# Two-lane audio kernel, last stage: routed attention recast in row quarters, with a table that places two clips

### What is the reference?

```python
def _L1_ffn_ref(hidden_states, ...):          # last stage; its input is also layer-normed once more ahead of it
    normed = _ln(hidden_states, g1, b1)
    scores = sigmoid(einsum('bld,d->bl', normed, Wr) + br)
    k = max(1, int(round(0.15 * l)))          # 37 of 249 tokens, those with the lowest scores
    _, idx = top_k(-scores, k)
    attn_mask = zeros((b, l), bool).at[arange(b)[:, None], idx].set(True)
    q, kk, v = ((normed @ W + b).reshape(b, l, 12, 16) for W, b in ((Wq, bq), (Wk, bk), (Wv, bv)))
    logits = einsum('blhd,bmhd->bhlm', q, kk) / sqrt(16)
    probs = softmax(logits, axis=-1)
    attn_out = einsum('bhlm,bmhd->blhd', probs, v).reshape(b, l, d) @ Wo + bo
    w = scores / (sum(scores, axis=1, keepdims=True) + 1e-06)
    pooled = einsum('bl,bld->bd', w, normed)
    mix_out = (normed + scores[..., None] * pooled[:, None, :]) @ Wm + bm
    h = hidden_states + where(attn_mask[..., None], attn_out, mix_out)
    n2 = _ln(h, g2, b2)
    return h + gelu(n2 @ W1 + bf1, approximate=False) @ W2 + bf2    # 768 hidden
# and around it: h = h + _L1_ffn_ref(_layernorm(h), ...)
```

### What does the change do?

The table `ROUTED_AT` with `lanes_timed` gives the order of steps on each engine, the second lane half a period behind the first; the table orders the program, and semaphores still say when a step may run. The keys stay packed, four heads in the four row quarters of a tile, and each head's product uses its 32 rows of query and key. Scores are made twice: by query, for the row maxima, and, after the negated maxima have been turned and added to a spare row of the queries (the keys hold ones there), by key, so that one exponential over all heads gives what is needed for the weighted sum. The sums of the exponentials come out of a column of ones in the values. Biases come from a row of the weights against a row of ones. The two layer norms take their two roots in one GpSimd step; scale and shift of the last norm are put into the copy on ScalarE; two sums move to GpSimd. Each lane has tiles of its own for xt, xm and x2. PE and ScalarE wait for all weights ahead of the first step.

```diff
+ROUTED_PERIOD = 90.0
+ROUTED_AT = {
+    "READ": 0.00, "RSTD": 1.24, "NORM": 1.64, "HB": 2.32, "ZS": 3.12, "TR": 3.41, "EZ": 3.62,
+    "RANKS": 4.04, "RK": 8.21, "XT": 12.20, "K": 17.12, "SEL": 22.62, "MX": 24.57, "SELM": 24.57,
+    "XSEL": 25.22, "KE": 26.33, "V": 27.25, "Q": 27.49, "VE": 27.95, "QE": 33.75, "S0": 34.60,
+    "M0": 35.18, "S1": 37.72, "M1": 38.98, "SH": 42.06, "QA": 42.24, "T": 42.35, "E": 43.35, "W": 44.11,
+    "HSB": 45.21, "CR": 49.40, "TK": 49.74, "CX": 49.94, "CT": 53.31, "CTXT": 55.21, "MT": 58.99,
+    "BACK": 62.03, "MXT": 65.49, "ASEL": 65.60, "MERGE": 65.78, "H1": 72.63, "RSTD2": 73.58,
+    "N3": 73.98, "T2": 74.38, "X2": 74.65, "UP0": 80.02, "H1B": 80.05, "GELU0": 80.82, "UP1": 80.82,
+    "GELU1": 81.62, "UP2": 87.04, "GELU2": 87.84, "DN": 88.24, "OUT": 93.30,
+}
...
+def both_tiles(row):
+    return bass.AP(row.tensor, row.offset, [list(row.ap[0]), [0, 2], list(row.ap[1])])
...
+def pe_turn(pe, first, out, src, eye):
+    return pe.matmul(out, src, eye, start=True, stop=True) if first else pe.transpose(out, src, eye)
...
+                if i == "HB":
+                    pool.wait_ge(l.pair_in, it + 1)
+                    if not_first(it):
+                        pool.wait_ge(l.h1_in, it)
+                    pool.tensor_tensor(l.hb[:], l.h[:], both_tiles(vec[0:HT, BF2, :]), ALU.add).then_inc(l.hb_in, 1)
...
+                if i == "H1B":
+                    pool.wait_ge(l.n2_in, it + 1)
+                    pool.wait_ge(l.hb_in, it + 1)
+                    pool.tensor_tensor(l.h1[:], l.h1[:], l.hb[:], ALU.add).then_inc(l.h1_in, 1)
...
+                if i == "K":
+                    pe.wait_ge(l.xt_in, it + 1)
+                    if not_first(it):
+                        pe.wait_ge(l.o_in, it)
+                    pe_project_slots(pe, l, wk, BANKS_RK, range(NG)).then_inc(l.k_out, 1)
...
-                u = i - SCORES
-                if 0 <= u < UNITS:
-                    if u == 0:
-                        pe.wait_ge(l.q_in, it + 1)
-                        pe.wait_ge(l.k_in, it + 1)
-                        pe.wait_ge(l.v_in, it + 1)
-                    elif u > 1:
-                        pe.wait_ge(l.eq_in, it * UNITS + u - 1)
-                    for g, hq, h in heads_of(u):
-                        last = pe.matmul(l.ps[0:ROUTED, hq, 0:TP], l.q[:, g, :], l.kpad[:, h, :],
-                                         start=True, stop=True)
...
+                if i == "S0":
+                    pe.wait_ge(l.q_in, it + 1)
+                    pe.wait_ge(l.k_in, it + 1)
+                    pe.wait_ge(l.v_in, it + 1)
+                    for g in range(2):
+                        for hq in range(HG):
+                            rows = slice(SLOT * hq, SLOT * (hq + 1))
+                            last = pe.matmul(l.ps[0:ROUTED, hq, g * TP:(g + 1) * TP], l.q[rows, g, :], l.k[rows, g, :],
+                                             start=True, stop=True, skip_group_check=True)
                     last.then_inc(l.s_out, 1)
+                if i == "S1":
+                    pe.wait_ge(l.s_max, it * 2 + 1)
+                    for hq in range(HG):
+                        rows = slice(SLOT * hq, SLOT * (hq + 1))
+                        last = pe.matmul(l.ps[0:ROUTED, hq, 0:TP], l.q[rows, 2, :], l.k[rows, 2, :], start=True, stop=True,
+                                         skip_group_check=True)
+                    last.then_inc(l.s_out, 1)
+                if i == "SH":
+                    pe.wait_ge(l.s_max, it * 2 + 2)
+                    for g in range(NG):
+                        last = pe_turn(pe, g == 0, l.ps[:, 0, g * ROUTED:(g + 1) * ROUTED],
+                                       l.shift[:, g, :, :].rearrange("r q s -> r (q s)"), ident[0:ROUTED, 0:ROUTED])
+                    last.then_inc(l.shift_t, 1)
-                if i == TURNED:
-                    pe.wait_ge(l.eq_in, it * UNITS + UNITS)
-                    for t in range(2):
-                        for h in range(HEADS):
-                            o = l.ps[0:HT, 1 + t, h * ROUTED:(h + 1) * ROUTED]
-                            src, eye = l.eq[:, h, t * HT:(t + 1) * HT], ident[0:ROUTED, 0:ROUTED]
-                            if t == h == 0:
-                                pe.matmul(o, src, eye, start=True, stop=True)
-                            else:
-                                last = pe.transpose(o, src, eye)
+                if i == "T":
+                    pe.wait_ge(l.q_shifted, it + 1)
+                    for g in range(NG):
+                        for t in range(2):
+                            for hq in range(HG):
+                                rows, at = slice(SLOT * hq, SLOT * (hq + 1)), (2 * g + t) * ROUTED
+                                last = pe.matmul(l.ps[0:HT, hq, at:at + ROUTED], l.k[rows, g, t * HT:(t + 1) * HT],
+                                                 l.q[rows, g, :], start=True, stop=True, skip_group_check=True)
                     last.then_inc(l.e_out, 1)
...
-                if i == ROWS:
-                    pe.wait_ge(l.den_in, it + 1)
-                    for h in range(HEADS):
-                        at = SLOT * (h % HG)
-                        last = pe.matmul(l.ps[at:at + SLOT, 0, h // HG * ROUTED:(h // HG + 1) * ROUTED],
-                                         l.den[:, h:h + 1].to_broadcast([HT, SLOT]), ident[0:HT, 0:ROUTED],
-                                         start=True, stop=True, skip_group_check=True)
-                    last.then_inc(l.den_out, 1)
...
+                if i == "TK":
+                    pe.wait_ge(l.craw_in, it + 1)
+                    for g in range(NG):
+                        last = pe_turn(pe, g == 0, l.ps[0:ROUTED, 1, g * P:(g + 1) * P], l.craw[:, g * ROUTED:(g + 1) * ROUTED],
+                                       ident[:])
+                    last.then_inc(l.tokens_out, 1)
+                if i == "CT":
+                    pe.wait_ge(l.ctx_in, it + 1)
+                    for c, n in enumerate(CT):
+                        last = pe_turn(pe, c == 0, l.ps[0:n, 0, c * ROUTED:(c + 1) * ROUTED], l.ctx[:, c * CW:c * CW + n],
+                                       ident[0:ROUTED, 0:ROUTED])
+                    last.then_inc(l.ctx_t, 1)
...
-            lanes_ahead(pe, L, stages, count, TRANSPOSE, DOWN)
+            lanes_timed(pe, L, stages, ROUTED_AT, ROUTED_PERIOD)
...
                     act.wait_ge(l.k_out, it + 1)
-                    act_keys(act, l, kb, BANKS_RK).then_inc(l.k_in, 1)
+                    act.activation(l.k[:, 0:2, :], l.ps[:, 2, 0:2 * TP].rearrange("p (g i) -> p g i", g=2), ACT.Copy)
+                    act.activation(l.k[:, 2, :], l.ps[:, 3, 0:TP], ACT.Copy).then_inc(l.k_in, 1)
...
-                    act.wait_ge(l.s_max, it * UNITS + u + 1)
-                    for g, hq, h in heads_of(u):
-                        last = act.activation(l.eq[:, h, 0:TOK], l.ps[0:ROUTED, hq, 0:TOK], ACT.Exp,
-                                              bias=l.neg[:, h:h + 1], accum_out=l.den[0:ROUTED, h:h + 1])
-                    last.then_inc(l.eq_in, 1)
...
+                if i == "E":
                     act.wait_ge(l.e_out, it + 1)
-                    act.activation(l.e[:].rearrange("p t h r -> p t (h r)"), l.ps[0:HT, 1:3, 0:HEADS * ROUTED],
-                                   ACT.Copy).then_inc(l.e_in, 1)
+                    act.activation(l.e[:], l.ps[0:HT, 0:HG, 0:NG * 2 * ROUTED], ACT.Exp).then_inc(l.e_in, 1)
...
+                    chain.link(dve.tensor_scalar(l.pair[:, 0, :], l.lnmv[:, :, 1], LN_EPS, None, ALU.add))
+                    chain.link(dve.reciprocal(l.inv[:], l.pair[:, 0, :]))
+                    chain.link(dve.tensor_tensor(l.inv[:], l.inv[:], l.lnmv[:, :, 1], ALU.mult))
+                    dve.tensor_scalar(l.pair[:, 1, :], l.inv[:], LN_EPS, None, ALU.add).then_inc(l.pair_in, 1)
...
+                if i == "NORM":
+                    dve.wait_ge(l.root_in, it + 1)
+                    if not_first(it):
+                        dve.wait_ge(l.sel_out, it)
+                    chain = linked(l.norm_chain, 2, it, l)
+                    for t in range(2):
+                        last = dve.tensor_scalar(l.hs[:, t, :], l.h[:, t, :], l.lnmv[:, t, 0:1], l.root[:, 0, t:t + 1],
+                                                 ALU.subtract, ALU.mult)
+                    chain.link(last)
+                    for t in range(2):
+                        last = dve.scalar_tensor_tensor(l.nm[:, t, 0:C], l.hs[:, t, :], l.root[:, 1, t:t + 1], row(G1),
+                                                        ALU.mult, ALU.mult)
+                    chain.link(last)
...
+                if i == "M0":
+                    dve.wait_ge(l.s_out, it * 2 + 1)
+                    src = l.ps[0:ROUTED, 0:HG, 0:2 * TP].rearrange("r q (g j) -> r g q j", g=2)[:, :, :, 0:TOK]
```

(135 more changed lines are left out.)

354 lines of the change are left out of this document (156 added, 198 removed).

### What did one profiled run look like?

How to read it: one execution, slowest core, us unless ns; L and a number is a source line. 1 busy time by engine, 2 the same in 40 slices (tenths; PEclk the granted TensorE clock), 3 DMA queues, 4 the chain that set the end, 5 groups by cost and what they waited for, 6 DMA issues and landing times. The chain is left out here.

```text
span 2947.5 us, 50797 instructions
## 1 busy us (share of the span) xinstructions
PE 2542.3 (86%) x19864; PEld 1655.4 (56%) x19864; DVE 1585.7 (54%) x4271; ACT 1383.4 (47%) x2308; POOL 181.3 (6%) x261
## 2 busy tenths in 40 slices
PE   6999999999984999966899999999974888898888
PEld 2444444444443666644566666665643766676776
DVE  4656666666654555545445544544435545456552
ACT  5777777787751333333242424242322434454343
POOL 0000000000000000011000000000000000000000
PEclk9999999999996999987799999999996877788787
DMA  0000000000000000000000000000001000000000
GB/s 30 5 3 3 5 3 5 3 3 3 0 0 17 1 1 0 0 12 26 1 2 2 2 2 2 2 2 2 2 2 65 6 3 2 5 5 5 5 5 6
DMA packets 12681, 18.18 MB, mean 6 GB/s; under 512 B 2187, under 2 KB 10976, under 8 KB 12384
## 3 DMA queue, kind: packets, MB, share of 16 engines
q1 hardware_dynamic: 12512, 15.84, 1.7%
HBM read 12.78 MB, written 3.06 MB: 5 GB/s over the span
## 5 line engine op out<-in xcount | busy, mean ns | idle before, releaser
L510 PE MATMUL tok_psum<-tok_h,tok_cw 128*128 128x500 f32 (+2 forms) x1504 | 681.6, 599 | 13.3 <-ACT tok_h L458 13.0
L510 PEld LDWEIGHTS tok_psum<-tok_h,tok_cw 128*128 128x128 f32 x1504 | 287.5, 198 | 308.5 <-issue 281.7
L610 DVE BATCH_NORM_STATS2 tok_stats<-tok_psum 128x6 f32<-128x500 f32 (+3 forms) x544 | 329.0, 640 | 185.1 <-PE tok_psum L510 116.1
L433 ACT ACTIVATE tok_h<-tok_psum,tok_vecs 128x500 f32<-128x500 f32 (+2 forms) x544 | 325.5, 646 | 156.8 <-DVE tok_stats L610 155.8
L458 ACT ACTIVATE tok_h<-tok_h,tok_aff 128x1000 f32<-128x1000 f32 (+4 forms) x272 | 304.5, 1152 | 62.2 <-DVE tok_aff L629 61.4
L2007 ACT ACTIVATE sink_row<-sink_psum 128x250 f32<-128x250 f32 x96 | 36.5, 380 | 366.4 <-PE sink_psum L1770 366.4
L772 DVE TENSOR_REDUCE att_shift<-att_psum 125x8 f32<-125x1992 f32 x48 | 107.2, 2234 | 111.9 <-PE att_psum L745 111.9
L1796 DVE TENSOR_REDUCE sink_shift<-sink_psum 125x8 f32<-125x1992 f32 x48 | 106.3, 2215 | 89.3 <-PE sink_psum L745 89.3
L745 PE MATMUL sink_psum<-sink_k,sink_q 32*125 32x250 f32 x1536 | 117.7, 426 | 41.6 <-DVE sink_shift L1796 14.6
L1770 PE MATMUL sink_psum<-sink_kt,sink_b 125*32 125x250 f32 (+1 forms) x2304 | 136.6, 385 | 11.8 <-DVE sink_b L2085 7.2
L776 ACT ACTIVATE att_e<-att_psum 125x2000 f32<-125x2000 f32 x48 | 88.2, 1837 | 119.3 <-PE att_psum L755 119.3
(11 more groups left out here) (365 smaller groups left out, 4224.5 us busy)
## 6 DMA issues: line engine op xcount, KB each, us to landing
tok_x<-in_x SPq DMA_DIRECT2D x16, 157.4 KB
out_h<-rout_o SPq DMA_DIRECT2D x16, 93.8 KB
out_h<-rout_o SPq DMA_DIRECT2D x16, 93.0 KB
rout_vec<-in_r_rows SPq DMA_DIRECT2D x1, 1344.0 KB
tok_cw<-in_cw SPq DMA_DIRECT2D x1, 896.0 KB
rout_w<-in_r_w SPq DMA_DIRECT2D x1, 768.0 KB, 7.7
sink_vec<-in_s_rows SPq DMA_DIRECT2D x1, 576.0 KB, 5.2
rout_w<-in_r_w SPq DMA_DIRECT2D x1, 576.0 KB, 9.8
```

The lines of the kernel that those rows point to most:

```text
L433: act.activation(dst, src, ACT.Identity, bias=vecs[:, layer, 0:1]).then_inc(l.evac[layer], 1)
L510: last = pe.matmul(to[:, 0:inside * HT], cw[:, 3 * (layer - 1) + t, :], src[:, first:first + stride * (inside - 1) + 1:stride, :], start=( ...
L610: dve.bn_stats(l.stats[layer][:, k, :], bank(l, layer, k)[:, 0:real]).then_inc(l.seen[layer], 1)
```

### What were the times without the change?

| | before |
|---|---|
| time, median of 3 | 2950.02 us (2946.92 to 2952.68) |
| profiled execution: its time, its span | 2949.24 us, 2947.5 us |
| mean granted TensorE clock, whole span | 0.904 |
| PE busy | 2542.3 us (86%) |
| DVE busy | 1585.7 us (54%) |
| ACT busy | 1383.4 us (47%) |

### What happened to the run time?

The edit saved 6.9% of the run time.

The changed kernel takes 2745.77 us (2741.34 to 2749.91, 4 runs) against 2948.47 us of the kernel before beside it: ratio 0.931, 95% interval 0.9292 to 0.9329. The prediction was 2783 us, range 2740 to 2845.

What follows compares the result with a forecast made beforehand. TensorE was taken to bound the routed turn in part, with steps both lanes take together as the rest. 8.8 + 4 - 2 + 7 + 5 = 22.8 us a turn, 182 in eight, less 15: 2950 - 167 = 2783 us, range 2740 to 2845.

Steps and rivals of the forecast that it cites:

- Row-quarter scores: Routed stage, first scores on TensorE: 48 records in row quarters make 3.7 us instead of 12.5, minus 8.8 us a turn.
- making them a second time: Routed stage: second scores by key replace the turns of the exponentials (8.0 us) at about half their cost, minus 4 us.
- 2 us of small turns: Routed stage, TensorE: the new small turns of shifts and context add about 2 us a turn.
- the work term: TensorE's shortened work in a routed turn: 8.8 us from first scores plus 4 from second scores, less 2 for small turns.
- 7 of 10.7 us of idle time: Routed turn: with lanes half a turn apart and fewer key copies, 7 of TensorE's 10.7 us idle come back.
- A higher clock: Routed stage, TensorE: denser work should bring a higher clock than 0.73 to 0.81, put at 5 us a turn.
- The key copies: Routed stage, ScalarE: 24 key copies become four, counted within the 7 us of idle time expected back.
- Edges: 15 us: Second lane starts and ends half a turn later, and TensorE waits for all weights first: 15 us charged to the kernel.
- The slower side: Fixed table puts one lane's step ahead of the other's ready work: 90 us a turn, about 3005 us; slower chance 0.03.

### Why was the prediction right, and which terms were off?

The forecast was that a turn of two clips loses 22.8 us and the kernel 167 us; the turn lost 27.9 us (86.0 to 58.1) and the kernel 203 us, to 2745.8 us, inside the stated range of 2740 to 2845 and near its lower end. Direction and mechanism held. The sizes were off, one of them by a factor of two, and as work came out smaller and clock and idle time larger, part of the error cancelled.

**The main cause.** The cheaper attention and the half-turn offset work together, and together they keep TensorE fed at full clock: its idle time a turn fell from 11.4 to 2.3 us and its granted clock rose from 0.81 to 0.97. With the new arithmetic but both lanes at the same step, the kernel took 2858.3 us, 94 us less than the kernel before beside it, where the whole change gave 203. With the old arithmetic and the lanes apart, one order took 3166.9 us (slower by 7.3%) and a better placed one 2934.8 us. The offset is worth 113 us on the new arithmetic, and new orders with it gave 17 us or less in the two tried on the old. The new arithmetic has more parts than the attention (biases out of the matmuls, wider copies on ScalarE, sums moved to GpSimd), and what those give was not taken apart.

**An estimate of the split**, worked out from busy time times mean clock, which puts TensorE's work of a turn at full clock at 74.6 x 0.81 = 60.4 us before and 55.8 x 0.97 = 54.1 us after: idle time gives 9.1 us; less work gives 6.3 / 0.81 = 7.8 us; the clock gives the rest of the 27.9 us, 11.0. Taken the other way round, the clock first, the work gives 6.3 / 0.97 = 6.5 us and the clock 12.3.

- *Row-quarter scores take 8.8 us off a turn, and making them a second time costs half as much as the turns of the exponentials (4 us saved); 2 us of small turns are added.* The first scores went from 12.5 to 3.4 us, 9.1 off. The turns of the exponentials cost 8.9 us, not 8.0: the forecast left out the first product of each clip, which stands on a line of its own. They became 3.05 us of second scores, 5.9 off. The small turns of shifts, sums and context cost 3.4 us, and 1.0 us for the row sums went: 2.4 added. Giving the first scores all 128 rows again cost 7.7 us a turn, 6.9 where the clock stayed up. But those "before" durations held the half clock; counted apart from it, the work term is 7.8 us and not 10.8.
- *7 of 10.7 us of idle time come back.* 9.1 of 11.4 did.
- *A higher clock gives 5 us.* This is the term that failed: about 11 us. The forecast gave no working for the 5. The mean in the turn's rows was known, but not when the clock was low. One turn of the kernel before has three stretches at half clock, each with a stretch of waits just ahead of it (the first number behind the length is TensorE's busy time, the last but two the clock):

```profile
2695.40:2699.00 3.60, 1.35 (x12) 1.12 (x13) 3.36 (x14) 3.49 (x9) 0.00 (x0) 1.00 0.00 0
2699.50:2713.20 13.70, 11.81 (x42) 8.49 (x41) 3.37 (x10) 5.38 (x20) 0.00 (x0) 0.50 0.00 0
2719.80:2723.20 3.40, 2.06 (x15) 1.34 (x13) 1.76 (x5) 3.25 (x16) 0.00 (x0) 1.00 0.00 0
2723.40:2737.10 13.70, 13.70 (x197) 12.77 (x197) 0.55 (x2) 3.41 (x8) 0.00 (x0) 0.50 0.00 0
2743.60:2747.00 3.40, 0.48 (x3) 0.18 (x2) 2.73 (x10) 0.00 (x0) 1.07 (x2) 1.00 0.00 0
2747.20:2754.00 6.80, 4.46 (x15) 3.52 (x16) 6.32 (x19) 2.57 (x5) 0.63 (x1) 0.50 0.00 0
```

  The first holds the values, the queries and the start of the scores; in the second TensorE was busy all the time, turning exponentials in 37-column pieces for both clips in a row; the third comes with the wait for the last norm. In the changed kernel such pieces of one clip lie between the other's projections (1.56 us of second scores, then 5.75 us of the down projection), and a low stretch is 3.4 us long; there are five in the six turns from 2331.6 to 2682.7 us:

```profile
2470.39 1.56 PE L2393 MATMUL rout_psum<-rout_q,rout_k 32*125 32x37 f32 x48 [0.36 <-DVE rout_q L2648]
2471.88 5.75 PE L2453 MATMUL rout_psum<-rout_w,rout_gl 128*125 128x192 f32 x24
```

```profile
2471.50:2474.90 3.40, 3.40 (x25) 3.33 (x22) 2.64 (x12) 0.91 (x1) 1.95 (x2) 0.53 0.00 0
```

- *The key copies count only as idle time won back.* In the kernel before that would be little: in two turns TensorE waited 3.1 us for a copy that stands behind them, against 10.9 us for the last norm. In the changed kernel few copies are worth more than that: with twelve copies a clip instead of two, the changed kernel took 2826.3 us. TensorE waited 2.5 us a clip, the clock dropped behind each wait, and 4.0 us of idle time became 9.2 us a turn.
- *Edges: 15 us.* 8 x 27.9 - 203 = 20 us. From the first output to the fifteenth a turn fell by 27.3 us (85.5 to 58.2), which leaves 16 us. In the last turn, from 2714.1 us on, one lane works alone, and the clock was 0.50 for 17.1 us.
- *The slower side, a table that stalls both lanes to 90 us a turn.* It did not happen with this table, but it is a real danger: my first table on the old arithmetic gave 108.9 us a turn. The 30 us that the forecast of 3005 us has for half a turn of offset came without working; half of 90 us is 45.

The clock's part was tested by itself. Keys packed and scores in row quarters, put alone into the kernel before, took 9.6 us a turn off ScalarE but only 2.0 us off the turn. The wait behind the key copies went, but of some 5.6 us by which TensorE's work shrank (the same estimate) its busy time shows 0.6, because the clock stayed at 0.50 for 30.6 us in a row and its mean fell to 0.74. And full-row scores, which cost 70 us with the lanes apart, cost 14 us with the lanes together, where the clock rose from 0.50 to 1.00 in the course of them and the mean from 0.77 to 0.82. That a saving in work can be lost to the clock, and the reverse, is shown by these two. Why is not: with the full-row scores TensorE also waited less at that very place, and with full-row scores and the lanes apart the clock was 0.50 for 23.8 us in which TensorE was busy throughout, wide work included. The Trainium skill, "TensorE: Matmul & The Clock Gate", section "What's actually happening", says that the clock has two levels and that recent activity releases it; the traces show the two levels, and show as well that records which call TensorE busy do not mean that the clock is up. What exactly the clock goes by, narrow work or short waits, was not settled here, nor how much of the gain a better order of the old arithmetic would reach.

### What carries over to other kernels?

Read the granted clock stretch by stretch beside the busy time, not as a mean: a busy engine at 0.50 is a cost that no wait shows, and a saving made in such a stretch can be lost again. Where two independent items share the engines, let the thin steps of one fall between the thick steps of the other, but place the steps finely for each engine, keep functions that need different ScalarE tables from alternating, and look at which copy stands ahead of the first waiting matmul. Test order and arithmetic apart: here neither alone, as tried, gave half of what both gave.

### What did the runs show of the hardware?

GpSimd slowed VectorE. In the changed kernel two sums moved to GpSimd, and one runs just as VectorE starts the norm; VectorE's pair of 125x192 scalings takes 1.34 us there, single ones 367 to 1056 ns, where the kernel before has 374 ns for each (371 to 380):

```profile
2503.25 0.99 POOL L2301 TENSOR_TENSOR rout_hb<-rout_h,rout_vec 125x384 f32<-125x384 f32 x1
```

```profile
2503.31 1.34 DVE L2569 TENSOR_SCALAR rout_hs<-rout_h,rout_lnmv,rout_root 125x192 f32<-125x192 f32 x2 [0.58 <-POOL rout_root L2295]
```

The first of the pair ends about 0.1 us behind the GpSimd sum, and the second takes its usual time. The Trainium skill, "SBUF — State Buffer", section "SBUF: two separate sides", says that VectorE and GpSimd share a pair of ports under an exclusive lock, for a VectorE instruction in a two-port mode or with two inputs in SBUF, so that the one that comes later blocks; the trace fits, though it does not show the mode. It cost some 0.6 us a clip on an engine that is busy 39.1 of 58.1 us. That it cost the kernel nothing was not tested.

A copy of 32x250 from PSUM took 369 ns on ScalarE, against 462 ns for the same shape with a bias in the kernel before.
